# A decoder layer on one core: other banks and another order for the first chain of products, head rows part by part, and scores behind the transposed scores

## What was changed

The output product of the first batch gets `bank[3]` and the query product `bank[7]`, with their bias rows issued ahead of the inputs; the selection products stand behind the output product. ScalarE's order follows. The 48 rows of a head are ordered part by part (`(c d)` for `(d c)`), so the store of key parts is made once and the loads of head rows are one for each part, half and batch. In the loop over pairs `scores_t` stands ahead of `scores`, filler products are put between the first scores, and the products that share `turn` in the expert stage move to later units. The memset of `kx` writes the same bits as f32 words.

```diff
+KPART = (0, 1, 2, 0, 1, 0)
-        later = {0: "o6", 1: "o7", 5: "att2_t1", 9: "wo1", 12: "b20", 16: "x2_t1", 20: "gate1", 27: "comb_t1",
+        later = {1: "o6", 5: "o7", 9: "att2_t1", 13: "wo1", 16: "b20", 20: "x2_t1", 24: "gate1", 30: "comb_t1",
                  41: "fin0", 48: "b21"}
...
-            return qx[:, 2 * b:2 * b + 2, :, 2:2 + KROWS].rearrange("p t h (d c) -> p (t h) d c", c=PARTS)
+            return qx[:, 2 * b:2 * b + 2, :, 2:2 + KROWS].rearrange("p t h (c d) -> p (t h) c d", c=PARTS)
...
-            sp.dma_start(stored[:, 0:3, :], kparts[:, 0:3, :]).then_inc(heads_done, 16)
-            sp.dma_start(stored[:, 3:5, :], kparts[:, 0:2, :]).then_inc(heads_done, 16)
-            sp.dma_start(stored[:, 5:6, :], kparts[:, 0:1, :]).then_inc(heads_done, 16)
+            sp.dma_start(stored[:, 0:3, :], kparts[:, :, :]).then_inc(heads_done, 16)
...
             for b in range(B):
-                for s in range(2):
-                    first = 0 if b else 2
-                    sp.dma_start(kx[TROWS * s + 2:TROWS * s + 2 + KROWS, b, first:PAIRS, :].bitcast(F32),
-                                 by_head[s][:, first:PAIRS, b * SK // 2:(b + 1) * SK // 2]).then_inc(kx_rows[b], 16)
+                for c in range(PARTS):
+                    for s in range(2):
+                        first, at_ = 0 if b else 2, TROWS * s + 2 + D * c
+                        sp.dma_start(kx[at_:at_ + D, b, first:PAIRS, :].bitcast(F32),
+                                     by_head[s, KPART[c]][:, first:PAIRS, b * SK // 2:(b + 1) * SK // 2])\
+                            .then_inc(kx_rows[b], 16)
...
@@ GpSimd, split_q1 (the copies of the first batch on ScalarE and VectorE change in the same way)
-                link(pool.tensor_copy(cols_16[:, :, :, 0:3], heads_f.unsqueeze(3).broadcast_to([P, 2 * H, D, 3])))
+                link(pool.tensor_copy(cols_16[:, :, 0:3, :], heads_f.unsqueeze(2).broadcast_to([P, 2 * H, 3, D])))
...
@@ ScalarE
             key_part(0, 1)
+            self_exp(0)
             key_part(1, 0)
-            self_exp(0)
             key_part(1, 1)
             key_part(2, 0)
+            take("att_t0", att_t[:, 0:S], turn[:, 0:S])
             key_part(2, 1)
-            take("att_t0", att_t[:, 0:S], turn[:, 0:S])
+            take_context(0)
+            take_context(1)
+            act.wait_ge(bv_ready, 1)
+            act.activation(bv_col[:, :], bank[5][:, 0:1], ACT.Copy).then_inc(bv_taken, 1)
...
-            take_context(0)
...
             self_exp(1)
-            take_context(1)
-            take("x1_t0", x1_t[:, 0:S], turn[:, 0:S])
...
+            take_mask(0)
+            take("x1_t0", x1_t[:, 0:S], turn[:, 0:S])
+            take_mask(1)
...
-            act.activation(q16[:, :, :, 0], flat_heads(turn[:, 0:S]), ACT.Copy).then_inc(q_high, 1)
+            act.activation(q16[:, :, 0, :], flat_heads(bank[7][:, 0:S]), ACT.Copy).then_inc(q_high, 1)
...
@@ TensorE
+            pe.wait_ge(qkv_taken, NT)
+            pe.wait_ge(in_row, 16)
+            pe.wait_ge(pads, 1)
+            bias_row(bank[3], "out_b")
             pe.wait_ge(in_col, 16)
             pe.wait_ge(att_ready, 1)
             tiles_t(turn, att, 0).then_inc(turn_full, 1)
+            keep_clock(2, bank[2])
+            pe.wait_ge(turn_free, full("att_t0"))
+            product(bank[3], att_t[:, 0:S], cl("out_w"), P, True).then_inc(turn_full, 1)
 
             pe.wait_ge(sel_ready, 6)
-            pe.wait_ge(qkv_taken, 3)
             pe.wait_ge(kpart_ready, 5)
             for a in range(2):
                 for j in range(3):
                     mm = pe.matmul(bank[1 + a][:, :], sel[:, j, a, :], k16[:, j, 0:SK], start=(j == 0), stop=(j == 2))
                 mm.then_inc(head_ready, 1)
 
-            pe.wait_ge(in_row, 16)
-            pe.wait_ge(pads, 1)
-            turn_begin("out_w0")
-            bias_row(turn, "out_b")
-            product(turn, att_t[:, 0:S], cl("out_w"), P, True).then_inc(turn_full, 1)
...
-            keep_clock(6, bank[4])
+            pe.wait_ge(v_taken, 2)
+            bias_row(bank[7], "bq")
 
             pe.wait_ge(x1_ready, 1)
-            turn_begin("x1_t0")
             tiles_t(turn, x1, 0).then_inc(turn_full, 1)
-            keep_clock(2, bank[4])
-            turn_begin("q0")
-            bias_row(turn, "bq")
-            product(turn, x1_t[:, 0:S], cl("wq"), P, True).then_inc(turn_full, 1)
-            keep_clock(8, bank[4])
+            keep_clock(2, bank[3])
+            pe.wait_ge(turn_free, full("x1_t0"))
+            product(bank[7], x1_t[:, 0:S], cl("wq"), P, True).then_inc(turn_full, 1)
+            keep_clock(7, bank[0])
...
             scores(0, 0)
+            keep_clock(3, turn)
             scores(0, 1)
+            keep_clock(4, turn)
             scores(1, 0)
+            keep_clock(4, turn)
...
             for r in range(LAST):
+                scores_t(r, 0)
                 if r + 2 < LAST:
                     scores(r + 2, 0)
-                scores_t(r, 0)
...
+                scores_t(r, 1)
                 if r + 2 < LAST:
                     scores(r + 2, 1)
-                scores_t(r, 1)
...
@@ VectorE
-            dve.memset(kx[:, :, :, :], -1.0).then_inc(kx_base, 1)
+            dve.memset(kx[:, :, :, :].rearrange("p b a n -> p (b a n)").bitcast(F32), MINUS_ONE_TWICE).then_inc(kx_base, 1)
```

More of the change, by code:

```diff
@@ L37 @@
 RAW = 5
-RING = 3
+KPART = (0, 1, 2, 0, 1, 0)
+MINUS_ONE_TWICE = -(1.0 + 0xBF80 / 2.0 ** 23)
 LN_EPS = 1e-5
@@ L298, in _ @@
             sp.wait_ge(kpart_ready, 2 * 3)
-            sp.dma_start(stored[:, 0:3, :], kparts[:, 0:3, :]).then_inc(heads_done, 16)
-            sp.dma_start(stored[:, 3:5, :], kparts[:, 0:2, :]).then_inc(heads_done, 16)
-            sp.dma_start(stored[:, 5:6, :], kparts[:, 0:1, :]).then_inc(heads_done, 16)
-            sp.wait_ge(heads_done, 16 * 3)
+            sp.dma_start(stored[:, 0:3, :], kparts[:, :, :]).then_inc(heads_done, 16)
+            sp.wait_ge(heads_done, 16)
             sp.wait_ge(kx_base, 1)
-            by_head = heads.rearrange("(a s) d j (u n) -> s (d j u) a n", s=2, u=2)
+            by_head = heads.rearrange("(a s) d j (u n) -> s (j u) d a n", s=2, u=2)
             for b in range(B):
-                for s in range(2):
-                    first = 0 if b else 2
-                    sp.dma_start(kx[TROWS * s + 2:TROWS * s + 2 + KROWS, b, first:PAIRS, :].bitcast(F32),
-                                 by_head[s][:, first:PAIRS, b * SK // 2:(b + 1) * SK // 2]).then_inc(kx_rows[b], 16)
+                for c in range(PARTS):
[4 more added lines that the diff above has]
+                            .then_inc(kx_rows[b], 16)
             for m in range(2 * EX):
@@ L367, in _ @@
             by_row = sel[:, :, :, :].rearrange("p j a (s r) -> p j (a s) r", s=2)
-            by_row = by_row[:, :, :, 2:2 + KROWS].rearrange("p j n (d c) -> p j n d c", c=PARTS)
+            by_row = by_row[:, :, :, 2:2 + KROWS].rearrange("p j n (c d) -> p j n c d", c=PARTS)
             unit = ident[:, 0:4 * D].rearrange("p (n d) -> p n d", d=D)
             for j, c in ((0, 0), (0, 3), (0, 5), (1, 1), (1, 4), (2, 2)):
-                pool.tensor_copy(by_row[:, j, :, :, c], unit).then_inc(sel_ready, 1)
+                pool.tensor_copy(by_row[:, j, :, c, :], unit).then_inc(sel_ready, 1)
             pool.wait_ge(in_mask, 16)
@@ L410, in split_q1 @@
                 pool.wait_ge(a_free, a_no["q1"] + 1)
-                link(pool.tensor_copy(cols_16[:, :, :, 0:3], heads_f.unsqueeze(3).broadcast_to([P, 2 * H, D, 3])))
-                link(pool.tensor_tensor(rest, heads_f, cols_16[:, :, :, 0], ALU.subtract))
-                link(pool.tensor_copy(cols_16[:, :, :, 3:5], rest.unsqueeze(3).broadcast_to([P, 2 * H, D, 2])))
-                pool.tensor_tensor(cols_16[:, :, :, 5], rest, cols_16[:, :, :, 3], ALU.subtract).then_inc(qx_by_g, 1)
+                link(pool.tensor_copy(cols_16[:, :, 0:3, :], heads_f.unsqueeze(2).broadcast_to([P, 2 * H, 3, D])))
+                link(pool.tensor_tensor(rest, heads_f, cols_16[:, :, 0, :], ALU.subtract))
+                link(pool.tensor_copy(cols_16[:, :, 3:5, :], rest.unsqueeze(2).broadcast_to([P, 2 * H, 2, D])))
+                pool.tensor_tensor(cols_16[:, :, 5, :], rest, cols_16[:, :, 3, :], ALU.subtract).then_inc(qx_by_g, 1)
             inv_sqrt(1, 0)
@@ L525, in _, with take_mask @@
                     .then_inc(head_taken, 1)
-            take_context(0)
-            act.wait_ge(bv_ready, 1)
-            act.activation(bv_col[:, :], bank[3][:, 0:1], ACT.Copy).then_inc(bv_taken, 1)
             self_exp(1)
-            take_context(1)
-            take("x1_t0", x1_t[:, 0:S], turn[:, 0:S])
-            for half in range(2):
+            def take_mask(half):
                 act.wait_ge(mt_ready, half + 1)
                 act.activation(mbias_t[:, 2 * half:2 * half + 2, :].rearrange("p k q -> p (k q)"),
-                               bank[3 + 2 * half][:, :], ACT.Copy).then_inc(mt_taken, 1)
```

(50 more changed lines are left out.)

## What the kernel has to compute

```python
# x: (2, 256, 128), ctx: (2, 512, 128), mask: (1, 1, 256, 512)
x = layernorm(x + self_attention(x))       # over the 2 batch entries at each position: 16 heads of 8
x = layernorm(x + cross_attention(x, ctx, mask))  # 16 heads of 8, 256 queries, 512 keys
x = layernorm(x + moe(x))                  # 8 experts, top 2, and one shared; 128 -> 512 -> 128, gelu

def cross_attention(q, k, mask):           # k is also v
    query, key, value = heads(q @ wq.T + bq), heads(k @ wk.T + bk), heads(k @ wv.T + bv)
    scores = einsum('bhqd,bhkd->bhqk', query, key) / sqrt(8)
    attn = softmax(where(mask == 0, -1e9, scores))
    return merge(einsum('bhqk,bhkd->bhqd', attn, value)) @ wo.T + bo
```

## The kernel as it stood

| what | value |
|---|---|
| time, median of 3 | 179.75 us (179.09 to 183.19) |
| profiled execution | 178.75 us, its span 177.0 us |
| TensorE busy | 149.9 us (85%) |
| VectorE busy | 133.4 us (75%) |
| ScalarE busy | 110.9 us (63%) |
| GpSimd busy | 82.1 us (46%) |
| mean granted TensorE clock | 0.953 |

### Its profile

One profiled execution on the slowest core, in us unless ns is written; L12 is line 12 of the kernel. 1 busy time (PEld: TensorE's weight loads), 2 busy tenths in 40 slices (PEclk: granted clock), 3 DMA queues, 4 the chain that ended last, 5 costly groups with the idle time before them and its releaser, 6 DMA issues.

```text
span 177.0 us, 3855 instructions
## 1 busy us (share of the span) xinstructions
PE 149.9 (85%) x1260; PEld 96.4 (54%) x1260; DVE 133.4 (75%) x373; ACT 110.9 (63%) x247; POOL 82.1 (46%) x130
## 2 busy tenths in 40 slices
PE   6991995479797999999999985999895999999950
PEld 5461475133342333333433454987784999899930
DVE  4998285686967688888695806578999678889972
ACT  2144547825758586876849785766654588788800
POOL 7094010000469743547363643378565355555621
PEclk9999699858999999999999999999999699999996
DMA  6830879700020423221222204300000150100001
GB/s 165 310 143 21 335 170 184 258 2 0 0 63 2 122 59 83 82 79 63 59 59 63 59 6 123 116 2 0 4 0 0 55 182 8 31 4 0 0 0 30
DMA packets 7348, 13.01 MB, mean 74 GB/s; under 512 B 713, under 2 KB 2850, under 8 KB 7330
## 3 DMA queue, kind: packets, MB, share of 16 engines
q1 hardware_dynamic: 7330, 12.79, 24.6%
HBM read 10.93 MB, written 1.85 MB: 72 GB/s over the span
## 4 chain that ended last, share of the span: by engine, by line
PE 50%; DVE 20%; issue 13%; ACT 8%; POOL 7%; POOLq 0%; DVEq 0%; ACTq 0%
PE bank L918 7%; PE bank L933 7%; PE bank L815 7%; PE bank L797 5%; PE bank L777 5%; PE bank L803 5%; DVE h_parts L1264 3%; PE bank L678 3%; DVE kx L1017 2%; DVE region_j L1133 2%; PE bank L671 2%; PE bank L666 2%; POOL h_parts L441 2%; DVE region_m L1255 2%; PE bank L725 1%
## 5 line engine op out<-in xcount | busy, mean ns | idle before, releaser
L1133 DVE CUSTOM_DVE_ANT_0 region_j<-bank,mbias 128x512 bf16<-128x512 f32 x64 | 41.5, 688 | 11.3 <-PE bank L777 11.3
L568 ACT ACTIVATE region_p<-bank 128x512 f32<-128x512 f32 x64 | 34.8, 600 | 19.4 <-PE bank L803 19.2
L933 PE MATMUL bank<-h_parts,split 128*128 128x256 f32 x216 | 39.0, 290 | 1.7 <-POOL h_parts L441 1.4
L918 PE MATMUL bank<-x_parts,split 128*128 128x256 f32 x216 | 38.7, 291 | 0.0
L933 PEld LDWEIGHTS bank<-h_parts,split 128*128 128x128 f32 x216 | 31.6, 195 | 3.2 <-POOL h_parts L441 2.1
L918 PEld LDWEIGHTS bank<-x_parts,split 128*128 128x128 f32 x216 | 31.4, 195 | 1.2 <-issue 0.8
L396 POOL TENSOR_TENSOR split<-raw,split 128x512 fp32r<-128x512 f32 x18 | 23.3, 1293 | 6.4 <-ACT split L490 6.3
L612 ACT ACTIVATE region_p<-bank,col 128x256 f32<-128x256 f32 x36 | 16.7, 467 | 8.7 <-PE bank L918 8.5
L612 ACT ACTIVATE region_m<-bank,col 128x256 f32<-128x256 f32 x36 | 16.7, 466 | 7.1 <-PE bank L918 7.1
L441 POOL TENSOR_TENSOR h_parts<-region_p,h_parts 128x256 fp32r<-128x256 f32 x18 | 14.0, 776 | 14.3 <-DVE h_parts L1264 12.6
L441 POOL TENSOR_TENSOR h_parts<-region_m,h_parts 128x256 fp32r<-128x256 f32 x18 | 14.0, 778 | 13.6 <-DVE h_parts L1264 13.6
(11 more groups left out here) (147 smaller groups left out, 249.6 us busy)
## 6 DMA issues: line engine op xcount, KB each, us to landing
raw<-w SPq DMA_DIRECT2D x18, 256.0 KB, 2.7
region_p<-weights SPq DMA_DIRECT2D x8, 256.0 KB, 3.8
heads<-region_p SPq DMA_DIRECT2D x1, 768.0 KB, 3.3
kx<-heads SPq DMA_DIRECT2D x2, 384.0 KB, 7.9
region_p<-ctx_w SPq DMA_DIRECT2D x1, 640.0 KB, 5.9
kx<-heads SPq DMA_DIRECT2D x2, 288.0 KB, 4.6
region_m<-mask SPq DMA_DIRECT2D x1, 512.0 KB, 7.2
heads<-region_p SPq DMA_DIRECT2D x1, 512.0 KB, 4.2
```

The lines of the kernel that those rows point to most:

```text
L568: act.activation(pt[:, (2 * r + s) % (2 * GH), 512 * j:512 * j + 512], a_bank(("T", r, j, s))[:, :], ACT.Exp, scale=HEAD_SCALE).then_inc(a ...
L918: mm = pe.matmul(bank[u % 4][:, 0:S], lhs[2 * o][:, w], rhs[:, b, :], start=(k == 0), stop=(k == 2))
L933: mm = pe.matmul(down_bank(n)[:, 0:S], lhs[2 * o + 1][:, w], rhs[:, u % 4, :], start=(hc == 0 and k == 0), stop=(hc == HC - 1 and k == 2))
L1133: dve.tensor_tensor_reduce(junk[:, n % 4, :], v_bank(("S", r, q, s))[:, :], mbias[:, q, :], 1.0, LOWEST, ALU.add, ALU.max, rowmax[:, 2 * b ...
```

## Forecast, written ahead of the run

The prediction took one engine-crossing chain, from first attention tile to first scores, as the bound where the change acts. Gains of 4.0 (chain), 1.3 (clock) and 0.9 us (later selection, GpSimd) sum to 6.2: 173.5 us, range 169.5 to 177.5.

## Measured

Run time went down by 7.7%.

The changed kernel took 165.94 us in the median (164.77 to 167.73) beside 181.3 us for the kernel before (179.09 to 183.19): a ratio of 0.9227, with a 95% interval of 0.9113 to 0.9341. The ratio is taken over the fast runs of each kernel, within 1.5% of its fastest, and so it is not the quotient of the medians. The profiled execution took 166.38 us against 178.75, 12.4 us less, its span 164.5 us against 177.0. That is twice the 6.2 us of the forecast, and the time is outside its range.

A forecast was written before the change was run, and what follows sets the result against it.

The forecast's parts named there:

- 1.3 us for the clock: In the 35 to 40 us stretch, at granted clock 0.50, filler products between the first scores should gain 1.3 us.
- the price of the selection: Behind the first transposes: six selection products, 2.56 us, ahead of the output product; moving them and its bias row gives 2.7.
- The chain on which the forecast rested: One chain crossing engines, from the first attention tile to the first scores, on which the kernel waits with no engine full.
- 4.0 were counted: First attention tile to first scores: 4.0 us counted of 4.5, as ScalarE now has a mask copy and head rows.
- two writes: ScalarE's query-part writes, 1.07 and 1.19 us: runs of eight elements take 0.6 us off each, 1.2 together.
- the 0.9 us for the later units and GpSimd: Later selection of the second batch's tails and quicker splitting on GpSimd: an estimated 0.9 us less.
- the 0.6 us counted: Query product's bias row, 0.69 us on the chain: issuing it ahead of its inputs gives up to 0.6 us.
- The reordered scores: Reordering the scores should be neutral where TensorE is full.
- The way to be slower: Twenty-four head-row loads, 11 us at 0.46 each; third pair waits some 8 us, time 182 us; chance of slower 0.07.

## Afterwards

### Why the prediction was wrong

The forecast was 173.5 us, 6.2 us less, with 169.5 to 177.5 as its range. It came to 165.94 us. The direction was right and each part that was put back alone cost time in its trace; the sum was half of what came. The 12.5 us between the two spans have no single cause; the order of the head rows and the memset are the largest of several. By the start of the expert stage the changed kernel is 10.7 us ahead. With one part of the change put back at a time, that lead shrank by 3.7 us (order of the head rows), 3.2 (memset), 2.0 (selection and bias row ahead of the output product), 1.4 (scores ahead of transposed scores) and 0.4 (fillers; the last two are counted from the first scores, as the run without fillers began those 0.8 us later and the run with the scores ahead 0.4 us earlier). That makes 10.7 us as well, which is partly chance: up to the first scores the change gained 6.9 us and the parts come to 6.4, behind them it gained 3.8 and the parts come to 4.3; the head rows come to 4.2 if counted from VectorE's first residual addition; and the bias row of the query product was not put back alone. The expert stage itself, up to unit 70 of 0 to 71, is another 1.7 us shorter.

The parts also share TensorE's clock. Ahead of the expert stage it was granted at half from 17.1 to 20.5 us and from 34.2 to 41.0 us before, and in the changed kernel at no time between 5 us and the expert stage. Putting back the memset, the place of the selection or the order of the head rows, or leaving out the fillers, each brought one half-clock stretch back there. TensorE was busy 3.27 and 5.31 us in the two stretches of before. At full clock that work would take half, so by an estimate at most 4.3 of the 10.7 us are the clock's; the forecast had 1.3 us for the clock, with its fillers, and took the price of the selection as it stood at half clock.

The chain on which the forecast rested did shrink, and a little more than it said: from the first transposes to the first scores it took 14.4 us before and 9.2 after, 5.2 less where 4.0 were counted. Most of the missing 6.3 us lies ahead of that chain, where 1.7 us were gained and none counted, and behind it.

**The memset was left out of the sum.** This is the step that failed outright: 3.2 us, half of the 6.3 that the forecast lacked. The change writes the constant of the key rows at the very start as f32 words; the forecast has no term for that. In the chain of waits the bf16 memset stands as 3.39 us with 3.41 us of "issue" behind it, which can be taken for a wait for the bias rows, but ScalarE had begun on those at 5.82 us. The memset itself took 6.88 us as 8192 bf16 elements, 3.47 as 4096 words of the same bits, and VectorE's first bias addition moved from 9.37 to 6.84 us. With the bf16 memset alone put back, the addition was at 9.37 again, the first residual addition 1.9 us later and the profiled execution 3.2 us longer; the other 1.3 us came with a half-clock stretch, in which the selection products took 2.56 us for 1.29. The Trainium skill, page "VectorE: DVE Perf Modes", section "Zero memsets can be issued as uint32 (trn2)", says that a memset takes one cycle per element whatever the type; the trace agrees, with 0.84 and 0.85 ns per element, here for a value that is not zero.

**The order of the head rows was counted mainly for two writes.** The forecast took 1.2 us off ScalarE's two writes of query parts; they gave 1.45 (1.07 and 1.19 us became 0.39 and 0.42). VectorE's last part, 1.13 us before and 0.43 after, shrank beside ScalarE's last write. With the old order put back, it took 1.7 us more from the first query copy to the query rows laid out for the scores, the clock then fell between the first scores (1.4 us more), and GpSimd's split of the second batch took 4.4 us for 2.9 (1.1 us more by the sixth pair). The step that failed is the size: 1.2 us counted, plus a part of the 0.9 us for the later units and GpSimd, and 3.7 measured.

**The output product ahead of the selection held, but the 2.56 us were a price at half clock.** The forecast put the gain from moving the selection products behind the output product at 2.7 us, which fits the comparison of the two traces: the first transposes moved by 1.7 us, the first residual addition by 4.7, so 2.9 lie between them. But the selection had run at a granted clock of 0.50, behind a stretch in which TensorE was busy 0.55 us of 4.10. At full clock it takes 1.29 us, and put back ahead of the product it delayed the residual by 1.4 us, not 2.9. The rest goes with the clock that the idle time ahead of it left; that the two belong together is argued from the traces, as no run put both back. Nor did the move take the selection off the chain: after, the chain still runs through its 1.29 us, ScalarE's copies of its result (1.26 us) and VectorE's work behind these, which ends at 22.36 us, as ScalarE's first query copy does at 22.33. The bias row of the query product gave the 0.6 us counted, by the traces alone: from the transposes of the first normalised tile to the query copy it took 2.28 us before, 1.66 after.

**The fillers were given what other parts earned.** The filler products between the first scores were to keep the clock full, for 1.3 us; they measured 0.4. Without them the clock stayed full to 30 us and fell only then (0.67 from 30 to 35 us), while the fillers' three groups of 0.86 to 1.09 us stand on the chain themselves.

**The reordered scores were called neutral; they gave 1.4 us.** The forecast said so of the stage where TensorE is full, and there it holds (60.6 us from the first exponential to the last with the scores ahead of the transposed scores, 60.2 with the new order). The gain was at the entry, where TensorE was not full and the first transposed scores stood behind scores that waited for a free bank.

**The later units were underrated.** Moving the products of the shared bank to later units of the expert stage shared 0.9 us with the split on GpSimd in the forecast. With the old table of units put back, TensorE waited 2.19 us for VectorE to take an output tile from the shared bank, as in the kernel before, and the expert stage took 65.7 us up to unit 70, for 62.4; some of that was a half-clock stretch behind the stall, as the kernel before, with the same stall and without that stretch, took 64.1.

**The way to be slower did not come about.** The forecast feared the many small loads of head rows. Twenty-four loads kept the queue for 8.3 us, 0.3 us each by the queue's rows, where it reckoned with 0.46 each at worst; no wait for them shows on the chain, and with four loads put back (as part of the old row order) the kernel was slower, not faster.

What stays open: how much of each part is the part itself and how much the half-clock stretch that it brings or avoids. Two runs, with the selection ahead and with the old row order, ended 0.6 and 2.2 us behind although they entered the expert stage 2.0 and 3.7 us behind, because a half-clock stretch of the changed kernel on units 35 to 43 (10.2 us for 8.8) was missing there.

### What to carry to other kernels

Before an operation on the chain is costed, look up its own duration: a piece of the chain followed by "issue" on the same engine may be one instruction. A price taken from a stretch at half clock is not what the work costs once the idle time ahead of it is gone; and a copy that gets cheaper on one engine should be looked for on every engine that makes it. Where a full stage makes a reordering neutral, look at its entry, and at who holds a shared bank.

### What the runs showed that was not expected

The bf16 memset was not only longer: it also began 0.85 us later (at 2.57 us in both traces that have it, against 1.72 for the f32 one in the other six), behind the same instruction; why is not shown. A copy to a stride of 12 bytes took ScalarE 1.06 us and in runs of 16 bytes 0.39, for the same 256 elements a partition; GpSimd's last subtraction of the split went from 1.21 to 0.68 us. The Trainium skill, page "SBUF — State Buffer", section "Door 1: The DMA port swizzle (why `[64,N]` ≈ `[32,N]`)", speaks of lines of 16 bytes, where each access that crosses to a new line costs; these numbers agree with that, without showing that it is the cause. Half-clock stretches moved by several microseconds with small shifts of what came before them: the stall of 2.19 us in the expert stage was followed by one in the run with the old units (100.02 to 104.02 us: a granted clock of 0.57), and in the kernel before by none.
